# A two-layer Perceiver on one core: score matmuls of 64 rows, a different order in the second cross attention, and the last quarter in fewer blocks

### Which function is being tuned?

```python
# x: 8 x 64 x 256, ctx: 8 x 1601 x 192, 16 heads
x = x + cross_attention(layer_norm(x), ctx)     # heads of 64, softmax over 1601 keys
x = x + gated_linear_attention(layer_norm(x))
x = x + mixture(layer_norm(x))                  # best of 8 experts
x = x + cross_attention_1(layer_norm(x), ctx)   # heads of 16, softmax over 1601 keys
# last quarter:
n = layer_norm(x); z = layer_norm(n) * gamma + beta
q, k = l2_normalize(z @ w_q), l2_normalize(z @ w_k)     # by head, and gates from g_q, g_k
x = x + sigmoid_attention(q, k, gates * (n @ w_v)) @ w_o + b_o
x = x + quantized_ffn(layer_norm(x))            # weights rounded to 8 bits, activations to 16
```

### What does the change do?

First cross attention: the 1601 keys are laid out as four banks of 401 columns (the 401st column of the first three carries no key and is masked), and the context's last 64 features hold half of the keys in rows 0 to 63 and the other half in rows 64 to 127. The 128 first features take three 128-row matmuls per bank as before; the 64 last ones take three 64-row matmuls per bank, in pairs that use different rows and different banks. The two halves of a tile run as wide, 64-row, 64-row, wide. The same is done where the queries are multiplied by the key weights (it replaces matmuls against queries padded with zeros).

```diff
+KB = M // 4
+KW = KB + 1
+M0 = 4 * KW
...
+def bank_keys(n):
+
+    return 2 * KB * (n % 2) + KB * (n // 2), KB + n // 3
...
+                            for a, (wt, q) in enumerate(((wkh, qh), (wkh, ql), (wkl, qh))):
+                                for h in range(2):
+                                    s = slice(64 * h, 64 * h + 64)
+                                    mm = pe.matmul(pK[:, 2 * part + h, :], wt[s, p - 1, w], q[s, r, :],
+                                                   start=(a == 0), stop=(a == 2))
+                                    if a == 2:
+                                        mm.then_inc(qk_mm, 1)
...
-                    def scores(t, j):
+                    def scores(t, half):
 
                         par, p = t // PAIRS, t % PAIRS
                         c = hl[par % 2]
-                        s, w = SEG[j]
                         qa = [m.quA[:, n, bass.ds(b + par, 1), p, :].rearrange("p o r -> p (o r)") for n in (0, 1)]
...
+                        if half == 0:
                             pe.wait_ge(exp_done, 1 + k0 + t)
                             if p == 0:
                                 pe.wait_ge(split, 1 + (b + par) * NSPLIT0 + 5)
...
-                            mm = pe.matmul(pS[:, s:s + w], q, k[:, s:s + w], start=(a == 0), stop=(a == 4))
-                        if j in (1, 3):
-                            mm.then_inc(s_done, 1)
+                        pair = (2 * half, 2 * half + 1)
+                        wide = ((qa[0], c.ah), (qa[0], c.al), (qa[1], c.ah))
+                        tall = ((qb[0], c.bh), (qb[0], c.bl), (qb[1], c.bh))
+
+                        def first_features(begins):
+                            for n in pair:
+                                s, w = bank_keys(n)
+                                for a, (q, k) in enumerate(wide):
+                                    mm = pe.matmul(banks[:, n, 0:w], q, k[:, s:s + w], start=(begins and a == 0),
+                                                   stop=(not begins and a == 2))
+                            return mm
+
+                        def last_features(begins):
+                            for a, (q, k) in enumerate(tall):
+                                for n in pair:
+                                    w, r = bank_keys(n)[1], slice(64 * (n % 2), 64 * (n % 2) + 64)
+                                    mm = pe.matmul(banks[:, n, 0:w], q[r], k[r, KB * half:KB * half + w],
+                                                   start=(begins and a == 0), stop=(not begins and a == 2))
+                            return mm
+
+                        parts = (first_features, last_features) if half == 0 else (last_features, first_features)
+                        parts[0](True)
+                        mm = parts[1](False)
+                        mm.then_inc(s_done, 1)
 
                     def values(t):
...
+                dve.memset(banks[:, 0:3, KB:KW], -1e30).then_inc(edged, 1)
 
...
-                        a, z = (0, 2 * BANK) if half == 0 else (2 * BANK, M)
                         if half == 0:
                             dve.wait_ge(nmax_done, 1 + k0 + t)
                         dve.wait_ge(s_done, 1 + (k0 + t) * 2 + half + 1)
-                        dve.tensor_reduce(mx[:, half:half + 1], pS[:, a:z], AX_X, ALU.max, negate=True).then_inc(mx_done, 1)
+                        dve.tensor_reduce(mx[:, half:half + 1], banks[:, 2 * half:2 * half + 2, 0:KW], AX_XY, ALU.max, negate=True).then_inc(mx_done, 1)
 
                     for t in range(T2 + 3 if last else T2):
```

```diff
-                            low_context(pool, c0, b + par + 2, hl[par], t % PAIRS - 4)
+                        if not last and 3 <= t % PAIRS < 3 + NSPLIT:
+                            low_context(pool, c0, b + par + 2, hl[par], t % PAIRS - 3)
...
                     def turn_maximum(t):
 
                         pe.wait_ge(neg_done, 1 + k0 + t + 1)
-                        pe.wait_ge(u_done, 1 + k0 + max(t - 1, least))
-                        pe.wait_ge(f_done, 1 + (b + max(t - 2, least) // PAIRS) * KC)
+                        pe.wait_ge(exp_done, 1 + (k0 + max(t, least)) * 2)
                         pe.transpose(pN, neg[:, :], idb[:, :]).then_inc(turned, 1)
 
                     def turned_scores(t, part):
...
+                    def values(t, part):
                         par, p, k = t // PAIRS, t % PAIRS, t % 2
                         v = vv[par % 2]
-                        pe.wait_ge(u_done, 1 + k0 + t)
-                        pe.wait_ge(shifted, 1 + k0 + min(t + 2, T2))
-                        if p == 0:
-                            pe.wait_ge(kv_lo, 1 + (b + par + 1) * NP)
-                            pe.wait_ge(f_done, 1 + (b + par) * KC)
-                        for n in range(MC):
+                        if part == 0:
+                            pe.wait_ge(u_done, 1 + k0 + t)
+                            if p == 0:
+                                pe.wait_ge(kv_lo, 1 + (b + par + 1) * NP)
+                                pe.wait_ge(f_done, 1 + (b + par) * KC)
+                        pe.wait_ge(low_done, 1 + (k0 + t) * 2 + part + 1)
+                        for n in range(CUT) if part == 0 else range(CUT, MC):
                             w = min(P, M - P * n)
-                            if n in (0, CUT):
-                                pe.wait_ge(low_done, 1 + (k0 + t) * 2 + (1 if n == 0 else 2))
                             pe.matmul(pU, high_bits(k, slice(n, n + 1))[0:w, 0, :], v[0:w, n, p, 0:65], start=(n == 0), stop=False)
                             mm = pe.matmul(pU[:, 32:65], low[0:w, k, n, :], v[0:w, n, p, 32:65], start=False, stop=(n == MC - 1))
-                        mm.then_inc(av_done, 1)
+                        if part == 1:
...
                             for j in (1, 0):
                                 scores(t, j)
+                        if t - 2 >= least:
+                            values(t - 2, 0)
                         if before:
                             turned_scores(t - 1, 0)
                         beside_piece(t, 0)
@@ -1475,7 +1480,7 @@
                         if before:
                             turned_scores(t - 1, 1)
                         if t - 2 >= least:
-                            values(t - 2)
+                            values(t - 2, 1)
                         beside_piece(t, 1)
```

```diff
+    def scales(self, dve, m, n):
+
+        w = m.late[("ff_w_in", "ff_w_out")[n]]
+        link = chained(dve, self.chain[n])
+        link(dve.tensor_reduce(self.am[:, n, :], w[:, :, :], AX_X, ALU.max, apply_absolute_value=True))
+        link(dve.tensor_scalar(self.dq[:, n, :], self.am[:, n, :], 1e-8, 1 / 127.0, ALU.max, ALU.mult))
+        link(dve.reciprocal(self.rs[:, n, :], self.dq[:, n, :]))
...
-    def round(self, dve, pW):
-
-        w1, w2, half = self.w1, self.w2, FC // 2
-        dve.wait_ge(self.scaled, 2 * FC)
-        link = chained(dve, self.chain2)
-        for n in range(2):
-            c = slice(half * n, half * n + half)
-            link(dve.tensor_scalar(w1[:, c, :], w1[:, c, :], 127.0, -128.0, ALU.min, ALU.max))
-            link(dve.tensor_scalar(self.w1q[:, c, :], w1[:, c, :], MAGIC, MAGIC, ALU.add, ALU.subtract))
-        for n in range(2):
-            c = slice(half * n, half * n + half)
-            link(dve.tensor_scalar(w2[:, c, :], w2[:, c, :], 127.0, -128.0, ALU.min, ALU.max))
-            dve.tensor_scalar(self.wo[:, c, :], w2[:, c, :], MAGIC, MAGIC, ALU.add, ALU.subtract).then_inc(self.wo_done, 1)
...
+        w, o, half = (self.w1, self.w2)[n], (self.w1q, self.wo)[n], FC // 2
         for h in range(2):
-            dve.wait_ge(self.w_t, h + 1)
-            dve.tensor_copy(self.wq[:, :, BANK * h:BANK * h + BANK], pW[:, h, :, :]).then_inc(self.w_c, 1)
+            c = slice(half * h, half * h + half)
+            dve.wait_ge(self.scaled[n], half * (h + 1))
+            dve.tensor_scalar(o[:, c, :], w[:, c, :], MAGIC, MAGIC, ALU.add, ALU.subtract).then_inc(self.rounded[n], 1)
...
+                    loaded(m, dve, "ff")
+                    w.scales(dve, m, 0)
+                    sums(0)
+                    sums(1)
+                    normalize(0)
+                    sums(2)
+                    normalize(1)
+                    sums(3)
+                    normalize(2)
+                    normalize(3)
...
         heads64(nc, m, "ah", qT, kT, vhl, o,
-                lambda c, t: gates[:, t, H // KC * c:H // KC * (c + 1)].unsqueeze(2).broadcast_to([P, H // KC, 16]), None)
-        project(nc, m, "ap", kT, m.late["a1_wo"], m.late["a1_bo"][:, :], src=o, w=w)
...
+                lambda c, t: gates[:, t, H // KC * c:H // KC * (c + 1)].unsqueeze(2).broadcast_to([P, H // KC, 16]), None,
+                lambda act, g: w.scale(act, m, 0, g))
+        l1_ffn(nc, m, d, w, o, kT, out)
...
+                    if n < FC:
```

(90 more changed lines are left out.)

632 lines of the change are left out of this document (330 added, 302 removed).

### What did one profiled run look like?

How to read it: one execution, slowest core, us unless ns; L and a number is a source line. 1 busy time by engine, 2 the same in 40 slices (tenths; PEclk the granted TensorE clock), 3 DMA queues, 4 the chain that set the end, 5 groups by cost and what they waited for, 6 DMA issues and landing times. The chain is left out here.

```text
span 1173.6 us, 24842 instructions
## 1 busy us (share of the span) xinstructions
PE 989.1 (84%) x9230; PEld 672.6 (57%) x9230; DVE 677.4 (58%) x1460; ACT 585.8 (50%) x912; POOL 668.3 (57%) x370
## 2 busy tenths in 40 slices
PE   5889999998999999978857778888888888875754
PEld 2357777776777777744444445566556566543422
DVE  4834554554545544423765666667667678428657
ACT  4645445544455455423524256657657656324522
POOL 5357787877787876520318136778678677521004
PEclk9999999999999999988877898999989899557778
DMA  9268989988998976703002174442443423002000
GB/s 301 70 144 179 183 170 188 184 177 161 175 178 173 188 163 128 127 20 144 2 1 57 43 187 105 120 110 66 120 101 75 109 53 77 1 26 105 1 1 18
DMA packets 243267, 129.97 MB, mean 111 GB/s; under 512 B 223139, under 2 KB 224054, under 8 KB 241974
## 3 DMA queue, kind: packets, MB, share of 16 engines
q1 hardware_dynamic: 243158, 128.43, 48.8%
HBM read 52.09 MB, written 0.52 MB: 45 GB/s over the span
## 5 line engine op out<-in xcount | busy, mean ns | idle before, releaser
L410 POOL TENSOR_TENSOR pl<-prob,ph 128x1601 bf16<-128x1601 f32 x64 | 207.3, 3239 | 121.6 <-ACT ph L512 118.0
L1340 POOL TENSOR_TENSOR x_low<-x_prob 128x1024 bf16<-128x1024 f32 (+1 forms) x128 | 199.0, 1573 | 111.3 <-ACT x_prob L1530 95.0
L468 PE MATMUL pU<-ctx_nh,pth 128*128 128x192 bf16 (+1 forms) x832 | 205.6, 247 | 4.2 <-DMA ptl<-pl 4.2
L505 ACT ACTIVATE prob<-pS,nmax 128x1601 f32<-128x1601 f32 x64 | 102.2, 1597 | 208.8 <-DVE nmax L545 208.8
L468 PE MATMUL pU<-ctx_nh,ptl 128*128 128x192 bf16 (+1 forms) x832 | 205.4, 247 | 0.0
L468 PE MATMUL pU<-ctx_nl,pth 128*128 128x192 bf16 (+1 forms) x832 | 205.3, 247 | 0.0
L453 PE MATMUL pS<-ctx_ah,quA 128*128 128x512 bf16 (+1 forms) x512 | 162.6, 334 | 11.8 <-ACT prob L505 5.6
L538 DVE TENSOR_REDUCE mx<-pS 128x1 f32<-128x1024 f32 (+1 forms) x128 | 124.5, 991 | 30.1 <-PE pS L453 27.4
L555 DVE TENSOR_SCALAR u<-pU,rinv 128x192 f32<-128x192 f32 x64 | 26.7, 417 | 161.4 <-PE pV L476 159.2
L1606 DVE TENSOR_REDUCE x_pS<-x_pS 128x1 f32<-128x1024 f32 x64 | 78.9, 1232 | 41.4 <-PE x_pS L1406 41.4
L512 ACT ACTIVATE ph<-prob 128x1601 bf16<-128x1601 f32 x64 | 98.7, 1542 | 5.9
(11 more groups left out here) (410 smaller groups left out, 2323.0 us busy)
## 6 DMA issues: line engine op xcount, KB each, us to landing
x_ks<-x_kh SPq DMA_DIRECT2D x128, 100.1 KB, 2.2
stN<-in_ctxn SPq DMA_DIRECT2D x24, 288.0 KB, 3.1
x_ks<-x_kl SPq DMA_DIRECT2D x64, 100.1 KB, 2.4
stB<-in_ctxT SPq DMA_DIRECT2D x16, 400.2 KB, 4.7
x_stA<-in_ctxT SPq DMA_DIRECT2D x8, 800.5 KB, 5.2
x_stB<-in_ctxT SPq DMA_DIRECT2D x16, 400.2 KB, 7.3
stA<-in_ctxT SPq DMA_DIRECT2D x8, 400.5 KB, 3.6
stA<-in_ctxT SPq DMA_DIRECT2D x8, 400.0 KB, 4.1
```

What stands on the lines that cost most here:

```text
L410: pool.tensor_tensor(pl[:, k, 0:M], prob[:, k, :], ph[:, k, 0:M], ALU.subtract).then_inc(lo_done, 1)
L468: mm = pe.matmul(pU[:, 0:DC], pr[0:w, k, n, :], cx[0:w, n, :], start=(n == 0 and a == 0), stop=(n == MC - 1 and a == 2))
L505: act.activation(prob[:, k, :], pS[:, 0:M], ACT.Exp, bias=nmax[:, k:k + 1], scale=SCALE, accum_out=rsum[:, t % 4:t % 4 + 1]).then_inc(exp_ ...
L1340: pool.tensor_tensor(low[:, k, chunks, :], prob[:, k, chunks, :], high_bits(k, chunks), ALU.subtract).then_inc(low_done, 1)
```

### How fast was the old version?

| What | Value |
| --- | --- |
| Median time | 1182.37 us |
| The profiled execution: time, span | 1175.56 us, 1173.6 us |
| TensorE / VectorE / ScalarE / GpSimd busy, share of the span | 84% / 58% / 50% / 57% |
| Mean granted TensorE clock | 0.907 of full |
| Stretch 80 to 300 us (first cross attention): TensorE, GpSimd busy | 216.73 and 168.42 of 220 us, clock 1.00 |
| Stretch 20 to 60 us (queries of the first cross attention): TensorE, VectorE, ScalarE busy | 34.59, 32.56 and 26.45 of 40 us |
| Stretch 1000 to 1040 us (end of the second cross attention): TensorE busy, clock | 30.87 of 40 us, 0.50 |
| Stretch 1100 to 1174 us: TensorE, VectorE, ScalarE busy | 42.13, 48.45 and 20.65 of 74 us |

### Did it help?

New time over old: 0.9513, so faster.

The changed kernel takes 1124.72 us (median of 4 runs, 1120.98 to 1127.51). The kernel before takes 1180.7 us as the median of 4 runs; its first three had given 1182.37 us. The ratio is 0.9513 with a 95% interval of 0.9452 to 0.9574: 56 us less. The profiled execution has a span of 1119.2 us where it was 1173.6, and the mean granted clock is 0.919 where it was 0.907.

What follows compares the result with a forecast made beforehand. The prediction took TensorE as the bound where the change acts first (216.7 of 220 us busy). Savings of 15 + 6 + 14 + 24 = 59 us from 1182 gave 1123 us, range 1098 to 1150.

Steps and rivals of the forecast that it cites:

- 15 us (scores): First cross attention's score matmuls: 22 us saved over 64 tiles, less 7 us for changes of kind and the second maximum.
- 6 us (queries): Queries of the first cross attention: half the matmuls and fewer, wider copies save 6 us.
- 14 us (second cross attention): Second cross attention: waits for the split context mostly go, and gaps at its half-clock end are filled, 5 us; together 14.
- 24 us (last quarter): Last quarter: 10 us from the second layer norm up to the heads, and 14 us behind the heads.
- the first three terms: The forecast savings for scores (15 us), queries (6 us) and second cross attention (14 us).
- The 14 us: Behind the last quarter's heads: merged blocks, single rounding, shorter maximum and store by parts save 14 us together.
- five passes to four and a half: First cross attention's scores: paired 64-row matmuls save half a pass, 0.34 us a tile, 22 us over 64 tiles.
- a share of 7: First cross attention: 7 us taken off for two changes of matmul kind per tile and the longer second maximum together.
- both steps: Second cross attention: most of 11.2 us of split-context waits goes by earlier splitting; its half-clock end gains 5 us more.
- The second step: End of the second cross attention, at half clock: the new order fills gaps around the maximum, 5 us.
- The feared other side: First cross attention's 64-row matmuls run one after another, queries gain nothing: 1194 us; slower by over 1% had chance 0.03.
- a pass and a half: First cross attention, per tile: three 64-row passes cost 1.5 passes if paired; run serially, a tile has six passes.

### Why the prediction held, and where its terms missed

The main cause of the measured 56 us is the last quarter, with 23.3 us the largest of its parts. With the whole last quarter put back into the changed kernel it took 1147.99 us, 23.3 us more than 1124.72; with the first cross attention and its queries put back, 1136.33 us, 11.6 us more; with the order of the second put back, 1130.89 us, 6.2 us more. The forecast was 1123 us, as a sum of 15 us (scores), 6 us (queries), 14 us (second cross attention) and 24 us (last quarter). That the total came within 2 us was in part luck: the first three terms, 35 us, measured 22.2 in the traces and 17.8 in the medians, and 8.0 us that the sum did not have made up for most of the difference.

**The last quarter, forecast 24 us, measured 24.2 us, close in both halves.** The forecast took 10 us from the second layer norm, one feed-forward scale and some products, up to the attention heads; that stretch went from 38.0 to 28.0 us. It took 14 us behind the heads, and the stretch from the masked queries to the end went from 82.6 to 68.3 us, where the heads themselves did not change. The 14 us were a lump without prices for its parts, so its agreement tests none of them. From the first statistics to the end TensorE's idle time fell from 52.3 to 33.9 us and its busy time from 68.2 to 62.5, at a mean clock of 0.75 and 0.82: most of the gain is a shorter chain of steps in which TensorE waits. The biggest single piece behind the heads has no term of its own in the forecast: from the first scaling of the hidden activations to the first result the time fell from 17.2 us (1151.47 to 1168.65) to 11.6 us (1103.33 to 1114.94). With the last quarter put back it was 17.2 us again. The kernel before, VectorE and then GpSimd in that stretch (timeline; start us, us):

```profile
1151.47 0.88 DVE L1960 TENSOR_SCALAR ff_hid<-ff_hid,ff_sc 128x512 f32<-128x512 f32 x2
...
1154.52 0.76 DVE L1960 TENSOR_SCALAR ff_hid<-ff_hid 128x512 f32<-128x512 f32 x2
1155.19 2.67 DVE L1960 TENSOR_SCALAR ff_hid<-ff_hid,ff_dq 128x512 f32<-128x512 f32 x2
...
1157.78 2.67 DVE L1960 TENSOR_SCALAR ff_hid<-ff_hid,ff_sc 128x512 f32<-128x512 f32 x2
...
1161.04 0.87 DVE L1960 TENSOR_SCALAR ff_hid<-ff_hid,ff_dq 128x512 f32<-128x512 f32 x2
...
1163.30 2.67 DVE L1960 TENSOR_SCALAR ff_hid<-ff_hid,ff_dq 128x512 f32<-128x512 f32 x2
1168.65 0.87 DVE L1964 SCALAR_TENSOR_TENSOR x<-ff_pX,ff_sc,x 128x256 f32<-128x256 f32 x2 [2.69 <-PE ff_pX L1977]
```

```profile
1154.16 6.01 POOL L1992 TENSOR_TENSOR ff_hl<-ff_hid,ff_hh 128x512 bf16<-128x512 f32 x4 [63.48 <-ACT ff_hh L1986]
1162.26 5.83 POOL L1992 TENSOR_TENSOR ff_hl<-ff_hid,ff_hh 128x512 bf16<-128x512 f32 x4 [2.09 <-ACT ff_hh L1986]
```

The same pair of operations takes 0.87 or 2.67 us, and the three long pairs lie beside GpSimd's subtraction of the high part. The pair right behind each start of GpSimd stays short (0.76 us at 1154.52), and there GpSimd's own first subtraction takes 2.12 us where its last one, with VectorE idle, takes 1.16. After the change ScalarE does the two multiplications, VectorE the rounding and the subtraction, and GpSimd nothing there:

```profile
1103.33 1.33 ACT L2070 ACTIVATE ff_hid<-ff_hid,ff_sc 128x512 f32<-128x512 f32 x2 [2.21 <-DVE ff_sc L2084]
...
1108.43 0.43 DVE L2126 TENSOR_SCALAR ff_hid<-ff_hid 128x512 f32<-128x512 f32 x1
1109.05 0.69 DVE L2129 TENSOR_TENSOR ff_hl<-ff_hid 128x512 bf16<-128x512 f32 x1 [0.19 <-ACT ff_hid L2073]
...
1114.94 0.88 DVE L2134 SCALAR_TENSOR_TENSOR x<-ff_pX,ff_step,x 128x256 f32<-128x256 f32 x2 [0.91 <-PE ff_pX L2044]
```

How much of the 5.6 us is the shorter chain and how much the missing neighbour was not tried apart. By an estimate from these rows the three long pairs hold 5.4 us more than three short ones would. The Trainium skill, page "SBUF — State Buffer", section "SBUF: two separate sides", says that VectorE and GpSimd share a pair of ports; when VectorE's instruction runs in a mode with two ports, or reads two operands from SBUF, whichever of the two engines comes first holds the pair for its whole instruction. The 2.67 us beside 0.87, and the 2.12 us beside 1.16, fit that; no run here shows that the ports are the cause.

**The scores, forecast 15 us, measured 8.7 us; the mechanism was right, one price too small.** The forecast took five passes to four and a half, 22 us, if two 64-row matmuls in different rows run together, and took off 7 us for two changes between the kinds of matmul per tile and for the second maximum, which became longer. They do run together: with all of them on the same rows the kernel took 1200.16 us, more than the kernel before, with a tile at 7.71 us instead of 6.70. But the tile went only from 6.83 to 6.70 us, 0.13 us or 8 us over 64 tiles, and the maxima from 435.2 to 426.5 us. The step that failed is the price of the changes: with four per tile instead of two the kernel took 1135.34 us, the stage 14.6 us and a tile 0.22 us more, which is 0.11 us for each change, so the two that are there cost about 14 us and not a share of 7. (By the medians of the two kernels it is 10.6 us, or 0.08 us each.) The Trainium skill, page "TensorEngine Tiling (Array Packing)", section "Key Properties", says that a change of tiling mode drains TensorE, and the trace agrees with 0.26 us instead of 0.17 at each change. The longer second maximum (0.99 us instead of 0.76) shows no cost: TensorE's list of waits between 100 and 440 us is empty after the change.

**The queries, forecast 6 us, measured 4.8 us** as the earlier start of the first maximum; with that attention as before it started 3.8 us later again. In the six traces with the changed queries it starts between 50.6 and 52.9 us.

**The second cross attention, forecast 14 us, measured 8.7 us, and not in the way that was forecast.** It was to lose most of the 11.2 us in which TensorE waited for the split context, counted as 9 us, and 5 us more at its end, where the clock is at half. With its order put back the stage took 334.7 us again, and the wait for the context was 11.1 us again, so the cause is this order. But both steps failed. The first took a wait that goes for time that is saved. The wait for the context went from TensorE's list, and others grew in its place: those for `x_prob` from 5.0 us (690 to 1040 us before) to 18.4 (670 to 1030 us after: 9.9 for the turned maximum, which now shares the bank of the turned scores, and 8.5 for the turned scores). From the first to the last maximum of the stage TensorE was idle for 50.8 us before and 53.7 after (51.6 to 54.5 over the six traces with the new order).

What fell is its busy time, from 284.0 to 272.4 us for the same number of matmuls (269.9 to 276.3 over the six traces), while the mean granted clock rose from 0.90 to 0.92, by the trace about 67 us at 1.2 GHz before and 51 after; an estimate from these two is 8 us less of work, of the 11.6. In the kernel before, TensorE waited for the context up to 742.1, 783.4 and 825.1 us, for 2.1 to 2.6 us each time, and stretches of 3.4 us at 1.2 GHz began at 742.5, 783.5 and 824.5 us; from 720 to 830 us the mean clock was 0.95. After the change it was 1.00 from 690 to 798 us, where no wait is longer than 1.8 us. With the order put back the busy time was 283.3 us and the clock 0.90 again. So the order brings this gain, and it shows as a higher clock and not as less waiting. That the clock held because the waits of over 2 us were gone fits these rows, but was not tested by itself, and the three parts of the order (values in two pieces, place of the maximum, earlier splitting) were not tried apart.

The second step was the 5 us at the end: over the last eight tiles, the maxima from 986.39 to 1028.21 us were 41.8 us before, and those from 962.08 to 1002.48 us 40.4 us after, 1.4 us instead of 5. Where the clock stood at half a tile went from 5.53 to about 5.4 us; it was 0.50 before from 1000 to 1040 us and 0.51 after from 980 to 1000 us. The forecast read the gaps around the maximum as room that the first part of the values would fill, but TensorE was busy for 16.3 of 20 us there before (1000 to 1020 us) and for 16.0 of 20 after, so the gaps stayed.

**What the sum did not have.** The output projection of the second cross attention and what leads to it fell from 13.7 to 9.4 us. The change there is the bias: before it was one more f32 matmul for each block of tokens, now GpSimd adds it early; the order of the matmuls changed too, and the two were not tried apart. It stayed at 9.4 us when the last quarter alone was put back. The part between the two cross attentions was 3.5 us shorter in the profiled run (201.3 and 197.8 us), but with the changed code it varies from 197.8 to 202.2 us over seven traces, so this is variation and no gain to explain. Of the 15 us that the three kernels with one stage put back leave over, 8.0 are these two and the 0.2 us ahead of the output projection; the other 7 are between the traces and the medians, whose runs lie up to 8.6 us apart, and stay open.

**The feared other side did not come.** Serial 64-row matmuls would have given 1194 us by the forecast; with the rows of the score matmuls made equal they gave 1200.16. A tile then takes 1.01 us more, 65 us over 64 tiles, which is the price that the forecast had for a pass and a half.

### What carries over to other kernels?

When a contraction has a rest of 64 rows, two such rests in different rows and banks cost one pass, but each change between that kind and the full one costs 0.11 us here, so they are worth it only when they are gathered: four changes per tile instead of two made the stage 14.6 us longer, where the whole rebuilding had made it 8.7 us shorter. Price a serial tail (layer norm, scale, round, store) by its chain of starts and not by busy shares: the last quarter gave 23.3 us, the scores and queries on the engine that is 84% busy 11.6. Do not book a wait that goes as time saved: here 11.2 us of waiting for the context went, TensorE's idle time in the stage grew by 2.9 us all the same, and the 8.7 us came with a shorter busy time at a higher mean clock (0.92 instead of 0.90). Compare idle time, busy time and granted clock of the stage before and after, and not one line of the list of waits.

### What was not expected of the hardware?

TensorE started a 64-row matmul together with one three places ahead of it in the program, when the three ahead of it used other rows: with the order changed from alternating rows to three and three, a tile took 6.71 us as before (6.70) and the kernel 1123.91 us, and the two of a pair still started together, 10 ns apart instead of 3. The Trainium skill, page "TensorE: Matmul & The Clock Gate", section "Step-by-step: what each phase is for", says that matmuls stay in program order and only weight loads are pulled ahead; between matmuls of different rows the trace here shows otherwise, if the engine was given them in the order in which the kernel writes them, and the measurement decides.

A VectorE operation on 128 by 4 elements took 2.33 us beside a GpSimd addition of 128 by 1024 (2.35 us), where a reciprocal of the same size took 0.16 us just before (timeline after):

```profile
1026.59 0.16 DVE L1894 RECIPROCAL a_back<-a_std 128x4 f32<-128x4 f32 x1
1026.75 2.35 POOL L1940 TENSOR_TENSOR x<-x,w_gl_lnw 128x1024 f32<-128x1024 f32 x1 [1.20 <-DVE a_x L1891]
1026.79 2.33 DVE L1896 TENSOR_TENSOR a_back<-a_back,a_std 128x4 f32<-128x4 f32 x1
```

It starts 0.04 us after GpSimd's and ends 0.02 us after it: here it takes as long as its neighbour and not as its own size would have it. What it would take alone was not tried.
